# Second GATv2 sweep: VectorE adds one tile's fetched rows; HGT products shared with ScalarE; last dense part in one block

**Profiler page.** The page is one execution under the profiler, slowest core; times in us unless marked ns, Lnnn a source line. Parts: engine busy times, 40 slices in busy tenths (PEclk is TensorE's granted clock), DMA queues, the critical chain, the costliest instruction groups (busy, mean ns, idle before and its releaser), DMA issues. The chain is left out here.

```text
span 8463.1 us, 113718 instructions
## 1 busy us (share of the span) xinstructions
PE 5727.8 (68%) x25450; PEld 4513.8 (53%) x25451; DVE 4779.2 (56%) x12594; ACT 2777.6 (33%) x9159; POOL 3685.4 (44%) x3860
## 2 busy tenths in 40 slices
PE   4555356665888557885677797776796676855666
PEld 3444356664667446664455576554584455643345
DVE  6444245554666645554688755877656777742223
ACT  0111034543555334442333333333333333210015
POOL 2444245552555235551455402555204555256640
PEclk9999978877999756667788898888897888976578
DMA  1000133343555334452666623666415666113330
GB/s 29 2 2 2 29 96 108 112 109 89 155 150 154 70 97 122 122 111 91 189 191 192 169 66 113 188 190 192 114 66 168 189 192 183 41 56 91 91 68 15
DMA packets 453630, 933.97 MB, mean 110 GB/s; under 512 B 109900, under 2 KB 207110, under 8 KB 453126
## 3 DMA queue, kind: packets, MB, share of 16 engines
q0 software_dynamic: 209536, 582.56, 26.7%
q1 hardware_dynamic: 239520, 346.64, 12.8%
q10 hardware_dynamic: 4326, 2.03, 0.1%
HBM read 789.17 MB, written 141.76 MB: 110 GB/s over the span
## 5 line engine op out<-in xcount | busy, mean ns | idle before, releaser
L1098 PE MATMUL bank<-arena,onehots 128*128 128x264 f32 (+3 forms) x6496 | 2072.2, 455 | 596.9 <-issue 251.5
L1075 PE MATMUL bank<-arena,spreads 128*128 x5568 | 1629.3, 405 | 496.1 <-issue 207.2
L1098 PEld LDWEIGHTS bank<-arena,onehots 128*128 128x128 f32 x6496 | 1400.7, 235 | 978.5 <-issue 438.6
L1030 POOL DMA_INDIRECT arena<-tab_l,slot_typed x1392 | 1316.8, 946 | 1127.4 <-DVE arena L1204 553.1
L1075 PEld LDWEIGHTS bank<-arena,spreads 128*128 128x128 f32 x5568 | 1115.5, 233 | 863.7 <-issue 756.4
L1030 POOL DMA_INDIRECT arena<-tab_l,slot_src x928 | 890.3, 959 | 729.6 <-issue 270.4
L886 ACT ACTIVATE onehots<-iota_row,slot_loc 128x128 f32<-128x128 f32 x1856 | 640.9, 392 | 1449.7 <-remote 723.7
L1301 DVE TENSOR_TENSOR acc<-acc,bank 128x264 f32 (+3 forms) x1624 | 655.0, 403 | 531.0 <-remote 298.9
L1204 DVE TENSOR_TENSOR arena<-arena,bank 128x512 f32<-128x512 f32 x928 | 631.1, 681 | 411.3 <-remote 215.9
L1227 DVE TENSOR_TENSOR bank<-bank,arena 128x512 f32<-128x512 f32 x696 | 482.3, 693 | 369.1 <-remote 328.5
L1030 POOL DMA_INDIRECT arena<-tab_l0a,slot_src x464 | 452.5, 975 | 509.6 <-issue 137.8
(11 more groups left out here) (376 smaller groups left out, 8195.3 us busy)
## 6 DMA issues: line engine op xcount, KB each, us to landing
spreads<-spread_dram SPq DMA_DIRECT2D x580, 256.0 KB
tab_l<-arena SPq DMA_DIRECT2D x150, 384.0 KB, 3.3
spread_dram<-spreads SPq DMA_DIRECT2D x116, 256.0 KB
onehot_dram<-onehots SPq DMA_DIRECT2D x58, 512.0 KB
onehots<-onehot_dram SPq DMA_DIRECT2D x58, 512.0 KB
arena<-tab_l,slot_typed POOLq DMA_INDIRECT x1392
arena<-tab_l,slot_src POOLq DMA_INDIRECT x928
arena<-tab_l0a,slot_src POOLq DMA_INDIRECT x464
```

The source lines that it names most:

```text
L1030: pool.indirect_dma_start(out=rows_sb[:, a, t, half:half + width], out_offset=None, in_=table[:, :], in_offset=bass.IndirectOffsetOnAxis(a ...
L1075: mm = pe.matmul(z[x.k % 2][:, t, 0:cw], spreads[:, x.k, t * P:t * P + P], qtab[:, block_no[w], 0:cw], start=True, stop=not gatv2)
L1098: mm = pe.matmul(sums[x.k % 2], onehots[:, x.a, GT * x.k + t, :], rhs, start=t == 0, stop=t == GT - 1)
```

**Old kernel.**

| what | value |
|---|---|
| median of three runs | 8474.63 us (8466.98 to 8477.54) |
| profiled execution, its own time | 8464.86 us |
| its span | 8463.1 us |
| granted TensorE clock, mean | 0.835 |
| TensorE / VectorE / ScalarE / GpSimd busy | 5727.8 / 4779.2 / 2777.6 / 3685.4 us |
| second GATv2 sweep | about 2050 to 2870 us of the span |
| HGT sweeps | about 4050 to 4850, 5250 to 6050, 6430 to 7230 us |
| last dense part | from about 8188 us to the end |

**Task.**

```python
# layer 0: GATv2, two sweeps (2 heads of 64, then of 128 features)
e = leaky_relu(xl[src] + xr[dst]); logit = einsum('ehc,hc->eh', e, att)
a = exp(logit - segment_max(logit)[dst]); alpha = a / segment_sum(a)[dst]
out = segment_sum(alpha * xl[src], dst)
# layer 2: HGT, three sweeps (8 heads of 32)
scores = sum(q[dst] * kt[src]); w = softmax of scores by dst
agg = segment_sum(V[src] * w, dst)
# layer 3: GIN, one sweep, and a dense part over 3125 rows
h1 = (segment_sum(x[src], dst) + x) @ W1 + b1        # 256 -> 1024
h1 = relu((h1 - mean(h1, 0)) * rsqrt(var(h1, 0) + eps) * gamma + beta)
out = layernorm(x + relu(h1 @ W2 + b2))              # 1024 -> 256
```

**Modification.** In the second GATv2 sweep (`vector_adds`) the identity product of the second tile of a group is left out; VectorE adds that tile's rows in PSUM, last in its slot, and ScalarE's Relu and all that follows come one slot later. In HGT, VectorE weighs 6 of 8 heads and ScalarE the other two, ahead of its denominator column; a fetch also waits for that column's signal. The last dense part becomes one block over pairs of row blocks.

```diff
+            vector_adds = gatv2 and not first
+            shared = H - 2 if hgt else H
-            LAG = dict(one_hots=0, turn=1, target=2, logit=3, weigh=14, add_up=15, keep=16)
+            LAG = dict(one_hots=0, turn=1, target=2, relu=2, logit=3, weigh=14, add_up=15, keep=16)
+            if vector_adds:
+                LAG.update(relu=3, logit=4, weigh=15, add_up=16, keep=17)
+                LOGITS, TURN_LOGITS, IN_TILE, ACROSS, POWERS = 11, 12, 12, 13, 14
...
+                            if hgt:
+                                pool.wait_ge(S["denominator_made"].sem, S["denominator_made"].at(BG * (s - 2) + k + 1))
+                                pool.sem_inc(tick.sem, 1)
...
-                                               qtab[:, block_no[w], 0:cw], start=True, stop=not gatv2)
-                                if gatv2:
+                                               qtab[:, block_no[w], 0:cw], start=True,
+                                               stop=not gatv2 or (vector_adds and t == 1))
+                                if gatv2 and not (vector_adds and t == 1):
                                     mm = pe.matmul(z[x.k % 2][:, t, 0:cw], ident[:, :],
...
-                        x = Group(i, w, LAG["target"])
+                        x = Group(i, w, LAG["relu"])
                         if x.there and gatv2:
-                            act.wait_ge(S["target_spread"].sem, S["target_spread"].at(x.g + 1))
+                            z_made = S["joined"] if vector_adds else S["target_spread"]
+                            act.wait_ge(z_made.sem, z_made.at(x.g + 1))
...
+                            if hgt:
+                                act.wait_ge(arrived[x.a][x.k].sem, arrived[x.a][x.k].at(32 * (x.use + 1)))
+                                for t in range(GT):
+                                    for h in range(shared, H):
+                                        act.activation(
+                                            wt[:, t, h, 0:C],
+                                            rows_sb[:, x.a, GT * x.k + t, v0 + h * C:v0 + (h + 1) * C], ACT.Copy,
+                                            scale=powers_sb[:, h, GT * x.k + t:GT * x.k + t + 1])
...
-                        dve.tensor_tensor(wt[:, :, :, 0:C], lane_split(src, C),
-                                          p.unsqueeze(3).to_broadcast([P, GT, H, C]), ALU.mult)\
+                        dve.tensor_tensor(wt[:, :, 0:shared, 0:C], lane_split(src, C),
+                                          p.unsqueeze(3).to_broadcast([P, GT, shared, C]), ALU.mult)\
...
+                        x = Group(i, w, LAG["target"])
+                        if x.there and vector_adds:
+                            dve.wait_ge(S["target_spread"].sem, S["target_spread"].at(x.g + 1))
+                            dve.wait_ge(arrived[x.a][x.k].sem, arrived[x.a][x.k].at(32 * (x.use + 1)))
+                            dve.tensor_tensor(z[x.k % 2][:, 1, 0:cw], z[x.k % 2][:, 1, 0:cw],
+                                              rows_sb[:, x.a, GT * x.k + 1, in0:in0 + cw], ALU.add)\
+                               .then_inc(S["joined"].sem, 1)
...
# layer 3, VectorE: statistics of a pair as soon as its hidden rows are there
+                    for s in range(NPAIR):
+                        dve.wait_ge(D_["hidden_sb"].sem, D_["hidden_sb"].at(4 * s + 4))
                         for m in range(8):
+                            op = dve.bn_stats(out=part[:, m, s, :], in_=hid[m][:, 2 * P * s:min(N, 2 * P * s + 2 * P)])
...
# after the second products of a pair: bias, Relu, residual, normalization; SyncE stores the pair
+                        dve.wait_ge(D_["product"].sem, D_["product"].at(s + 1))
...
+                    for s in range(NPAIR - 1):
+                        sp.wait_ge(M["normed"].sem, M["normed"].at(s + 1))
+                        sp.dma_start(out[2 * P * s:2 * P * s + 2 * P, :].rearrange("(j p) c -> p j c", p=P),
+                                     X[:, 2 * s:2 * s + 2, :]).then_inc(written.sem, 16)
```

More of the change, by code:

```diff
@@ L835, in gnn_kernel @@
         att = sb("att", [P, 2 * D])
-        names = ("oh_made", "oh_turned", "spread_made", "target_spread", "activated", "multiplied_rows", "raw_made",
+        names = ("oh_made", "oh_turned", "spread_made", "target_spread", "activated", "joined", "multiplied_rows", "raw_made",
                  "logits_made", "logits_turned", "mid", "cols_made", "cols_spread", "shifted_made", "powers_made",
@@ L1201, in weigh @@
                         wt = lane_split(weighted[:, x.k % 2, :, 0:wc], wc // H)
-                        src = rows_sb[:, x.a, GT * x.k:GT * x.k + GT, v0:v0 + H * C]
-                        p = pat[:, :, GT * x.k:GT * x.k + GT].rearrange("p h t -> p t h")
-                        dve.tensor_tensor(wt[:, :, :, 0:C], lane_split(src, C),
-                                          p.unsqueeze(3).to_broadcast([P, GT, H, C]), ALU.mult)\
+                        src = rows_sb[:, x.a, GT * x.k:GT * x.k + GT, v0:v0 + shared * C]
+                        p = pat[:, 0:shared, GT * x.k:GT * x.k + GT].rearrange("p h t -> p t h")
+                        dve.tensor_tensor(wt[:, :, 0:shared, 0:C], lane_split(src, C),
+                                          p.unsqueeze(3).to_broadcast([P, GT, shared, C]), ALU.mult)\
                            .then_inc(S["weighted_made"].sem, 1)
@@ L1284, in slot_fn @@
                             dve.tensor_reduce(r, lane_split(pr, C), AX, ALU.add).then_inc(S["raw_made"].sem, 1)
-                        if w % (BG if gin else G16) == 0 and not (isinstance(i, int) and G16 * i + w < LAG["keep"]):
-                            block_no = next_blocks(mybir.EngineType.DVE, 0, G16 * i + w - LAG["keep"], BG if gin else G16)
+                        if w % (BG if gin else G16) == 0 and not (isinstance(i, int) and G16 * i + w < LAG["keep"] // 2 * 2):
+                            ahead = LAG["keep"] % 2
+                            block_no = next_blocks(mybir.EngineType.DVE, ahead, G16 * i + w - LAG["keep"] + 2 * ahead,
+                                                   BG if gin else G16)
                         x = Group(i, w, LAG["keep"])
@@ L1374, in edge_pass @@
             if gatv2:
-                per_group += ("activated",)
+                per_group += ("activated",) + (("joined",) if vector_adds else ())
             if hgt or gatv2:
@@ L1402, in gnn_kernel @@
         straight = sig("straight")
+        affine, written = sig("affine"), sig("written")
         def sweep(eng, *stages):
@@ L2565, in layer_3 @@
             hid.append(sums_flat[:, 0:NP])
-            turned = [PS[0][:, 0:D], PS[7][:, 0:D]]
-            hp = [[PS[1], PS[2]], [PS[3], PS[4]]]
-            rows_in = vecs[:, D:3 * D].rearrange("p (a c) -> p a c", a=2)
-            with nc.Block() as block:
+            part = vecs[:, D:D + 48 * NPAIR].rearrange("p (m c f) -> p m c f", m=8, f=6)
+            mv = sums_flat[:, NP:NP + 16].rearrange("p (m f) -> p m f", f=2)
+            sd, root, sc, bi, minus_halves = [sums_flat[:, NP + 16 + 8 * i:NP + 24 + 8 * i] for i in range(5)]
@@ new lines, in layer_3, with turned_bank, unit_bank, _ @@
+            sums = sums_flat[:, NP + 64:NP + 64 + 2 * D].rearrange("p (b c) -> p b c", b=2)
+            xT = spreads[:, 0:4, :].rearrange("p (a k) n -> p a k n", a=2)
+            def turned_bank(s):
+                return PS[7 * (s % 2)][:, :].rearrange("p (k n) -> p k n", k=2)
+            def unit_bank(u):
+                return PS[1 + u % 6][:, :].rearrange("p (m n) -> p m n", m=2)
+            with nc.Block() as block:
+                @block.tensor
+                def _(pe):
+                    def turn(s):
+                        if s > 1:
+                            pe.wait_ge(D_["turned_sb"].sem, D_["turned_sb"].at(s - 1))
+                        for b in range(blocks_in(s)):
+                            for k in range(2):
+                                op = pe.transpose(turned_bank(s)[:, k, P * b:P * b + P],
+                                                  acc[:, 2 * s + b, P * k:P * k + P], ident[:, :])
+                        op.then_inc(D_["turned"].sem, 1)
+                    turn(0)
+                    for s in range(NPAIR):
+                        if s + 1 < NPAIR:
+                            turn(s + 1)
+                        n = P * blocks_in(s)
+                        pe.wait_ge(D_["turned_sb"].sem, D_["turned_sb"].at(s + 1))
+                        for u in range(4):
+                            if 4 * s + u > 5:
+                                pe.wait_ge(D_["hidden_sb"].sem, D_["hidden_sb"].at(4 * s + u - 5))
+                            for m in (2 * u, 2 * u + 1):
+                                for k in range(2):
+                                    op = pe.matmul(unit_bank(4 * s + u)[:, m % 2, 0:n], w1[:, k, m * P:m * P + P],
+                                                   xT[:, s % 2, k, 0:n], start=k == 0, stop=k == 1)
```

(129 more changed lines are left out.)

**Estimate beforehand.** The prediction took TensorE to bound the second GATv2 sweep and VectorE as the fullest engine in HGT. Its GATv2, HGT and last dense part terms gave 8474.6 - 65 - 65 - 55 = 8290 us, range 8205 to 8390.

**Outcome.** Run time went up by 1.3%.

The changed kernel takes 8582.04 us, the median of 7 runs (8546.77 to 8603.92), against 8476.77 us for the kernel before on the same chip: a ratio of 1.0127, 95% interval 1.0108 to 1.0146. It is slower by about 105 us where a gain of 185 us was predicted.

What follows compares the result with a forecast made beforehand.

Steps and rivals of the forecast that it cites:

- HGT: 0.13 us of VectorE a slot: Three HGT sweeps: VectorE's product shrinks from 512 to 384 elements a lane; 90 us over 696 slots, taken as 65.
- Fetches now wait for it too: HGT sweeps: ScalarE's four small products, at most 0.34 us each, fit in the slot, but fetches also wait for ScalarE.
- The prediction's way to the other side: HGT: held-back fetches and sums add 0.2 us a slot; GATv2 loses its gain: 8559 us; chance of slower 0.03.
- GATv2: 0.28 us a slot: Second GATv2 sweep: TensorE drops about 0.46 us a slot, VectorE adds about 0.42; 0.28 over 232 slots, 65 us gained.
- Last dense part: 55 us: Last dense part: batch statistics run beside the first products, normalization and stores beside the second; 55 us gained from both.

**Why the prediction was wrong.**

The main cause of the slowdown is the fetch's new gate in HGT, its wait for ScalarE's denominator column, together with the ScalarE products that make it later. With the gate taken out and VectorE weighing all 8 heads again the kernel took 8459.71 us, 0.9967 of the kernel before (0.9954 to 0.9980); with both, 1.0127. The traces show how: while GpSimd issues fetches one after the other, some 0.4 of TensorE's semaphore updates reach VectorE and ScalarE over 2 us late, and TensorE, VectorE and ScalarE all stand, in HGT for 0.56 to 0.58 us a slot instead of 0.28 to 0.32. Long runs of fetches even became rarer, but the gate moved the fetches onto TensorE's work: 0.88 to 0.90 of the matmuls with a recorded update ended during such a run, 0.60 to 0.62 before. One more wait, for TensorE's sum ahead of each fetch, brought that back to 0.60 to 0.62 and made it 8299.96 us, 0.9791 (0.9766 to 0.9816).

- **HGT: 0.13 us of VectorE a slot, taken as 65 us gained; lost 144 us.** The price was right: the weighing fell from 681 to 549 ns. The step that failed is the one from the fullest engine to the bound. VectorE had 119.98 of 150 us busy and was taken to set the slot; but of a slot of 3.43 us about 0.3 us were stands of all engines, which a shorter product does not shorten. With each fetch also waiting for TensorE's sum, sharing the weighing was worth 3 to 7 us a sweep, 16 us in all and not clear of noise; that wait without sharing took 48 us from each sweep.
- **"Fetches now wait for it too" was named, and not priced.** The prediction asked only whether ScalarE's added work fits in its slot. It does: 84.87 of 150 us. But with ScalarE's work left out and only the wait kept, the sweeps were still 73 us longer in all than with both undone (8525.22 us, 1.0044). The prediction's way to the other side, in which the later ScalarE signal holds back fetches, had 139 us for HGT; 144 us came. It had no price for late updates, so that the sizes agree is in part luck, and it was given too little chance.
- **GATv2: 0.28 us a slot, 65 us gained; lost 37 us.** TensorE did get freer (2.96 to 2.66 us a slot) and VectorE took 2.44 us with the new sum, so neither filled a slot of 3.63 us. What was missed is the slot's delay: a place comes free a slot later, its rows are needed at the old distance, and one slot of slack is lost. With both products back on TensorE and the delay kept, the sweep was 860.6 us against 844.8 us before, and TensorE waited 54.2 us for fetched rows instead of 0.8 us; the other half came with VectorE's sum. These are single traces, and changed sweeps differ by 11 us among themselves. A wait for TensorE ahead of each fetch brought the changed sweep to 837.1 us; by which mechanism stays open.
- **Last dense part: 55 us; 59 us came.** TensorE's wait for the batch statistics fell from 39.8 to 11.6 us, and normalization and stores overlap the second products. This term was read from its own stage, one wait that ended last, and it held.
- **The range** of 8205 to 8390 us, with 0.95 for faster, came from adding three gains whose stages had idle time that the prediction had not explained.

Open: why TensorE's updates, and almost no others, are late while GpSimd issues indirect fetches. That they are late is recorded, and that a wait for TensorE's sum ahead of each fetch makes updates over 2 us late rarer in HGT (0.14 to 0.17 instead of 0.35 to 0.39) is shown; the cause in the chip was not tried.

**What to carry to other kernels.**

In a pipeline of slots, look for the time in which all compute engines stand before pricing a shorter instruction: while it is there, no engine's busy share is the bound. When a change moves the event that frees a buffer, price the fetch that waits for it, and whether the fetches will then be issued while TensorE works, before asking whether the engine that does the freeing has room. Where a queue of indirect fetches runs without a pause and TensorE's semaphores come late, try a wait for a recent TensorE result ahead of each fetch; here that was worth 48 us a sweep even without the sharing.

**What the runs showed of the hardware.**

In the sweeps in which GpSimd issues indirect DMAs, many of TensorE's semaphore updates came 3 to 6 us after the profile's end of the matmul, and held ones were let go most often 0.06 us apart; in the seven stretches of over 60 us between two indirect DMAs of the kernel before, from 3 us after the first of the two on, none of 984 was over 0.02 us late. This holds at a granted clock of 1.00 and 2 GB/s (0.80 of 123 late by over 2 us during runs of indirect writes) and does not come from a low clock alone (0.60 without fetches: 0 of 60). VectorE's were never late by 0.4 us; ScalarE's by over 0.4 us in at most 0.03 of the recorded cases in the changed HGT sweeps and 0.10 where a fetch also waits for TensorE's sum, by up to 2.8 us, and in none before the change. One indirect DMA keeps GpSimd for 945 to 990 ns with 0.30 us to the next, so the two of a slot take 2.5 to 2.6 us of a slot of 3.4 us, which leaves 0.8 to 0.9 us for pauses.
